# Layer norm from per-tile statistics with the router scores inside it, and a token list built from bf16 compares in two halves

## The edit

The constants' stage is gone: its loads and fills stand inside layer 0's norm, the tokens' loads first, then the inputs of lambda and the router's weights. The norm takes bn_stats of each tile (count, mean and sum of squares of the even and of the odd elements), ScalarE centres the tiles, and each quarter starts when its own load is in. The scores are multiplied within the norm, one group of four tiles behind the transposes. The masks are made in the norm, and the stack copies are shared between ScalarE (11) and GpSimd (5). The list's one-hot operands are bf16, each compared in one operation for 8 columns; since bf16 can't hold a token's number, its row (0 to 127, by ScalarE) and its tile (0 to 31, by GpSimd) are multiplied in apart and added up in one matrix multiply of 144 columns, and VectorE joins the two at the end.

```diff
@@ -51,86 +52,71 @@
+def load_tokens(sp, R, D):
+    for c in range(4):
+        sp.dma_start(R.x[:, c * 8:(c + 1) * 8, :], D["L0_attn_x"].rearrange("(t p) d -> p t d", p=P)[:, c * 8:(c + 1) * 8, :]).then_inc(R.x_in[c], 16)
+
+
+def load_small(sp, R, D, K):
+    for t, name in enumerate(("L0_attn_lambda_q1", "L0_attn_lambda_k1", "L0_attn_lambda_q2", "L0_attn_lambda_k2")):
+        sp.dma_start(K.lam4[0:1, t, :], D[name]).then_inc(K.lam_loads, 16)
+    sp.dma_start(R.wr[0][:], D["L0_ffn_Wg"]).then_inc(R.wr_in, 16)
+    sp.dma_start(R.wr[1][:], D["L1_ffn_w_router"]).then_inc(R.wr_in, 16)
...
+def lambda_on_vector(nc, R, K, dve):
+
+    lam4, lam_sum, row = K.lam4, K.lam_sum, K.lam_row_t
+    dve.wait_ge(K.lam_loads, 16 * 4)
+    nc.vector.tensor_tensor(lam4[0:1, 0, :], lam4[0:1, 0, :], lam4[0:1, 1, :], ALU.mult).then_inc(K.lam_chain, 1)
...
@@ -207,69 +195,112 @@
...
+            def moments(c):
+                if layer == 0:
+                    dve.wait_ge(R.x_in[c], 16)
+                for t in range(c * TC, (c + 1) * TC):
+                    last = nc.vector.bn_stats(stats[:, t, :], R.x[:, t, :])
+                link(last)
+                mean_of = [stats[:, cs[c], i] for i in (1, 4)]
+                parts = [stats[:, cs[c], i] for i in (2, 5)]
+                nc.vector.tensor_tensor(within[:, cs[c]], parts[0], parts[1], ALU.add)
+                nc.vector.tensor_tensor(spread[:, cs[c]], mean_of[0], mean_of[1], ALU.subtract)
+                link(nc.vector.tensor_tensor(away[:, cs[c]], mean_of[0], mean_of[1], ALU.add))
+                nc.vector.tensor_scalar(away[:, cs[c]], away[:, cs[c]], -0.5, None, ALU.mult).then_inc(away_ready, 1)
+                nc.vector.tensor_tensor(spread[:, cs[c]], spread[:, cs[c]], spread[:, cs[c]], ALU.mult)
+                link(nc.vector.tensor_scalar(within[:, cs[c]], within[:, cs[c]], 1.0 / C, EPS, ALU.mult, ALU.add))
+                nc.vector.scalar_tensor_tensor(out=var[:, cs[c]], in0=spread[:, cs[c]], scalar=0.25, in1=within[:, cs[c]],
+                                               op0=ALU.mult, op1=ALU.add).then_inc(var_ready, 1)
 
             def scale(c):
                 dve.wait_ge(rstd_ready, c + 1)
+                dve.wait_ge(centred, c + 1)
                 nc.vector.tensor_tensor(xn[:, cs[c], :], xn[:, cs[c], :], wide(rstd[:, cs[c]]), ALU.mult).then_inc(xn_ready, 1)
 
...
+        @block.gpsimd
+        def _(pool):
+            if layer == 0:
+                fill_constants(nc, R, K, pool)
+            if layer == 0:
+                cut_masks(nc, R, pool, K)
+            for c in range(CH):
+                pool.wait_ge(var_ready, c + 1)
+                nc.gpsimd.tensor_tensor(rstd[:, cs[c]], var[:, cs[c]], R.half[:], ALU.pow).then_inc(rstd_ready, 1)
+                if layer == 0 and c == 0:
+                    place_masks(nc, R, K)
+
         @block.sync
         def _(sp):
+            if layer == 0:
+                load_tokens(sp, R, D)
+                load_small(sp, R, D, K)
             load_weights(sp, R, D, layer, 0)
+            if layer == 0:
+                spread_masks(sp, R, K)
             for c in range(CH):
                 sp.wait_ge(xn_ready, c + 1)
...
-            for c in range(CH):
-                act.wait_ge(centred, c + 1)
-                if c:
...
+                act.wait_ge(away_ready, c + 1)
+                for t in range(c * TC, (c + 1) * TC):
+                    last = nc.scalar.activation(xn[:, t, :], R.x[:, t, :], ACT.Identity, bias=away[:, t:t + 1])
+                last.then_inc(centred, 1)
+                if c:
+                    evacuate(2 * c - 2)
+                    evacuate(2 * c - 1)
+            evacuate(GROUPS - 2)
+            evacuate(GROUPS - 1)
...
+            if layer == 0:
+                pe.wait_ge(K.cut, 7)
+                pe.wait_ge(K.lam_chain, 7)
+                nc.tensor.matmul(R.ps[:, 7, 0:HEADS], R.ones[0:1, :], K.lam_row_t[0:1, :], start=True, stop=True).then_inc(K.lam_chain, 1)
+
+            def logits(i):
+                pe.wait_ge(evacuated, i + 1)
+                for t in range(4 * i, 4 * i + 4):
+                    last = nc.tensor.matmul(R.ps[:, LOGITS_BANK, t * EXPERTS:(t + 1) * EXPERTS], R.xnT[:, t * P:(t + 1) * P], R.wr[layer][:],
+                                            start=True, stop=True)
+                last.then_inc(R.scored, 1)
+
+            for i in range(GROUPS):
                 pe.wait_ge(xn_ready, (4 * i) // TC + 1)
                 if i >= 4:
                     pe.wait_ge(evacuated, i - 3)
                 for j in range(4):
                     last = nc.tensor.transpose(R.ps[:, i % 4, j * P:(j + 1) * P], xn[:, 4 * i + j, :], R.ident[:])
                 last.then_inc(turned, 1)
...
+def spread_masks(sp, R, K):
+
+    sp.wait_ge(K.masks_cut, K.n_cut + 16)
...
@@ -353,59 +402,54 @@
...
+        place_b = bf("place_b", [P, TOPK * NT])
+        tile_b = bf("tile_b", [P, TOPK * NT])
+        CHUNK = 8
+        CHUNKS = TOPK * NT // CHUNK
+        RING = 4
+        at_place = [bf(f"at_place{q}", [P, CHUNK, P]) for q in range(RING)]
+        at_tile = [bf(f"at_tile{q}", [P, CHUNK, TILES]) for q in range(RING)]
+        numbers = [bf(f"numbers{q}", [P, CHUNK, 2, TILES]) for q in range(RING)]
...
+        def fill_stack(copy, i):
+
+            buffer, t = R.stack[i // 4], i % 4
+            rows = R.fixed[:, 2 * layer + t % 2, :].unsqueeze(1).broadcast_to([P, SLOTS, SEQ])
+            copy(buffer[:, :, t, :], rows)
 
         @block.gpsimd
         def _(pool):
             if layer == 0:
-                n_cut[0] = build_masks(nc, R, pool, fine, fixed, masks_cut)
-
...
+            for c in range(CHUNKS):
+                pool.wait_ge(tile_chunks, c + 1)
+                if c >= RING:
+                    pool.wait_ge(used_chunks, c - RING + 1)
+                js = slice(c * CHUNK % NT, c * CHUNK % NT + CHUNK)
+                nc.gpsimd.tensor_tensor(numbers[c % RING][:, :, 1, :], at_tile[c % RING][:], R.tile_of[:, js].unsqueeze(2).broadcast_to([P, CHUNK, TILES]),
+                                        ALU.mult).then_inc(block_chunks, 1)
...
+                R.attn_loads = load_for_attention(nc, sp, R, D)
             load_weights(sp, R, D, layer, 4)
             load_biases(sp, R, D, layer)
+            if layer == 0:
+                sp.wait_ge(R.attn_in, 16 * R.attn_loads)
...
             for c in range(CHUNKS):
-                if c in BY_POOL:
-                    pe.wait_ge(pool_chunks, BY_POOL.index(c) + 1)
-                else:
-                    pe.wait_ge(dve_chunks, BY_DVE.index(c) + 1)
-                pe.wait_ge(tile_chunks, c + 1)
+                pe.wait_ge(place_chunks, c + 1)
+                pe.wait_ge(row_chunks, c + 1)
+                pe.wait_ge(block_chunks, c + 1)
                 for i in range(CHUNK):
-                    last = nc.tensor.matmul(R.ps[:, 3, 0:TILES], at_place[c % 4][:, i, :], at_tile[c % 3][:, i, :],
+                    last = nc.tensor.matmul(R.ps[:, 3, 0:2 * TILES], at_place[c % RING][:, i, :], numbers[c % RING][:, i, :, :].rearrange("p k t -> p (k t)"),
                                             start=(c == 0 and i == 0), stop=(c == CHUNKS - 1 and i == CHUNK - 1))
                 last.then_inc(used_chunks, 1)
...
             if layer == 0:
-                act.wait_ge(masks_spread, 16 * 7)
-            for buffer in R.stack:
-                for t in range(4 if layer == 0 else 1):
-                    rows = R.fixed[:, 2 * layer + t % 2, :].unsqueeze(1).broadcast_to([P, SLOTS, SEQ])
-                    nc.scalar.copy(buffer[:, :, t, :], rows)
+                for i in (0, 1, 2, 4, 5, 6, 8, 9, 10, 12, 13):
+                    fill_stack(nc.scalar.copy, i)
+            else:
+                for i in range(0, 16, 4):
+                    fill_stack(nc.scalar.copy, i)
             act.wait_ge(gap_ready, 1)
             nc.scalar.activation(gap[:], gap[:], ACT.Exp).then_inc(gap_exp, 1)
+            for c in range(CHUNKS):
+                act.wait_ge(tile_chunks, c + 1)
+                if c >= RING:
+                    act.wait_ge(used_chunks, c - RING + 1)
+                nc.scalar.activation(numbers[c % RING][:, :, 0, :], at_tile[c % RING][:], ACT.Copy, scale=R.row_of[:, 0:1]).then_inc(row_chunks, 1)
 
...
@@ -482,32 +525,30 @@
...
             link(nc.vector.tensor_tensor(flat(place[:]), R.ps[:, 1, 0:NT * E], flat(upto[:]), ALU.add))
+            link(nc.vector.tensor_tensor(slots[:], place[:], bases[:].unsqueeze(1).broadcast_to([P, NT, E]), ALU.add))
+            for k in range(TOPK):
+                link(nc.vector.tensor_tensor(picked[:], onehot[k][:], slots[:], ALU.mult))
+                link(nc.vector.tensor_reduce(slotf[:, k, :], picked[:], AX.X, ALU.add))
+            link(nc.vector.tensor_copy(sloti[:], slotf[:].rearrange("p k t -> p (k t)")))
+            nc.vector.tensor_scalar(placei[:], sloti[:], P - 1, None, ALU.bitwise_and)
```

(207 more changed lines are left out.)

33 lines of the change are left out of this document (9 added, 24 removed).

## The program it belongs to

```python
xn = layernorm(x)                       # mean and variance over the 128 features of a token
probs = softmax(xn @ Wg)                # 8 experts; layer 1 uses the router's scores alike
topv, topi = top_k(probs, 2)            # the two best experts of each token
gates = topv / sum(topv)
pos = cumsum(one_hot(topi)) - 1         # place of the token within its expert
keep = pos < cap                        # layer 0 only
g = silu(sum over the two of gate * expert_mlp(xn))   # 128 -> 512 -> 128
x = x + attention(xn) * g               # 16 sequences of 256 tokens, 16 heads
```

## Where the time went without the edit

| what | value |
|---|---|
| median of 3 runs | 1466.48 us (1461.51 to 1468.99) |
| the profiled execution | 1462.16 us, span 1460.3 us |
| busy over the span | PE 1147.6 (79%), DVE 833.3 (57%), ACT 780.2 (53%), POOL 636.6 (44%) |
| layer 0: constants, norm, router | 0 to about 112 us |
| layer 0: experts, then attention | from about 112 us |
| layer 1: norm and router | to about 915 us, then experts and attention |
| granted TensorE clock, stretches 0:116, 116:420, 420:600, 600:846, 846:920, 920:1200, 1200:1460 | 1.00, 0.91, 0.95, 0.86, 0.50, 0.88, 0.84 |
| PE busy in 116:846 and 920:1460 | 601.4 and 446.9 us |
| one quarter of the norm (from one sum over x to the next) | 6.27 us |
| other rates | POOL copies 128x256 f32 in 433 ns and multiplies 128x256 f32 in 728 ns; 16 stack copies of 1.9 us on ACT in layer 0's router |

### Its profile

How to read it: one execution, slowest core, us unless ns; L and a number is a source line. 1 busy time by engine, 2 the same in 40 slices (tenths; PEclk the granted TensorE clock), 3 DMA queues, 4 the chain that set the end, 5 groups by cost and what they waited for, 6 DMA issues and landing times. The chain is left out here.

```text
span 1460.3 us, 38358 instructions
## 1 busy us (share of the span) xinstructions
PE 1147.6 (79%) x12504; PEld 864.0 (59%) x12504; DVE 833.3 (57%) x1690; ACT 780.2 (53%) x1820; POOL 636.6 (44%) x950
## 2 busy tenths in 40 slices
PE   1578999488889788889887157899957788888785
PEld 1478999355555555556554156799935455555553
DVE  5285666377776576777741338466635555555641
ACT  2254555227677677677765130455524555555553
POOL 2356555012545455545554315566502233434434
PEclk9999999669999999999998555899967888878888
DMA  5401222131223222232200240122211122222210
GB/s 144 116 13 53 67 65 65 50 96 50 58 74 76 55 53 57 57 79 71 53 18 8 72 116 1 51 67 66 65 43 49 49 60 54 56 60 56 53 42 26
DMA packets 144614, 86.42 MB, mean 59 GB/s; under 512 B 16546, under 2 KB 138036, under 8 KB 144468
## 3 DMA queue, kind: packets, MB, share of 16 engines
q1 hardware_dynamic: 135828, 66.72, 17.4%
q0 software_dynamic: 8640, 17.71, 4.9%
HBM read 30.06 MB, written 15.60 MB: 31 GB/s over the span
## 5 line engine op out<-in xcount | busy, mean ns | idle before, releaser
L1382 DVE TENSOR_REDUCE at_maxima<-ps 128x2 f32<-128x512 f32 (+1 forms) x576 | 375.8, 686 | 267.2 <-PE ps L1075 239.9
L1271 ACT ACTIVATE at_probs<-ps 128x512 f32<-128x512 f32 x576 | 324.7, 598 | 120.3 <-PE ps L1075 98.0
L1074 PE MATMUL ps<-tables 64*128 64x256 bf16 (+1 forms) x2304 | 236.6, 266 | 139.0 <-DVE at_maxima L1382 51.0
L1075 PE MATMUL ps<-stack 62*128 62x256 bf16 (+3 forms) x3072 | 275.2, 261 | 1.5 <-issue 1.5
L1074 PEld LDWEIGHTS ps<-tables 64*128 64x128 bf16 x2304 | 93.9, 97 | 247.1 <-issue 212.2
L675 ACT ACTIVATE ex_hid<-ps,ex_w 128x128 f32<-128x128 f32 x568 | 162.0, 370 | 128.9 <-PE ps L648 99.8
L604 POOL DMA_INDIRECT ex_rows<-xn_rows,ex_ids_now x142 | 154.9, 1091 | 105.4 <-PE ps L639 61.6
L1075 PEld LDWEIGHTS ps<-stack 62*128 62x128 bf16 (+1 forms) x3072 | 170.5, 101 | 13.9 <-issue 1.0
L708 DVE COPY ex_w<-weights 128x1156 f32 x142 | 112.0, 789 | 104.2 <-issue 103.1
L963 POOL DMA_INDIRECT at_chosen_y<-list_out,at_slot x128 | 136.0, 1062 | 55.4 <-issue 29.3
L648 PE MATMUL ps<-ex_rowsT,ex_w 128*128 128x128 f32 x1136 | 155.8, 281 | 0.2
(11 more groups left out here) (181 smaller groups left out, 1591.0 us busy)
## 6 DMA issues: line engine op xcount, KB each, us to landing
stack<-at_pieces SPq DMA_DIRECT2D x192, 128.0 KB, 2.7
stack<-at_pieces SPq DMA_DIRECT2D x192, 64.0 KB
list_out<-ex_result SPq DMA_DIRECT2D x142, 64.0 KB
weights<-in_L_w SPq DMA_DIRECT2D x4, 1024.0 KB, 5.6
weights<-in_L_w SPq DMA_DIRECT2D x16, 256.0 KB, 6.4
xn_rows<-xn SPq DMA_DIRECT2D x8, 512.0 KB, 3.2
ex_rows<-xn_rows,ex_ids_now POOLq DMA_INDIRECT x142
x<-in_L_attn_x SPq DMA_DIRECT2D x4, 512.0 KB, 6.1
```

The costliest lines, as they stand in the source:

```text
L1074: return nc.tensor.matmul(fine(bank, j), R.eye[tile, j, :], mask[tile], start=(j == 0), stop=True, skip_group_check=(j > 0))
L1075: return nc.tensor.matmul(bank[:, j - 2, :], left(j - 2)[tile], right(j - 2)[tile], start=False, stop=True, skip_group_check=True)
L1271: nc.scalar.activation(probs[:, (n // 3) % 2, n % 3, i * 512:(i + 1) * 512], t_bank[i], ACT.Exp, scale=SCALE).then_inc(t_free, 1)
L1382: nc.vector.tensor_reduce(by_half[:, h0:h0 + heads, a], s_bank[i].rearrange("p (m k) -> p m k", k=P * (late + 1)), AX.X, ALU.max).then_inc ...
```

## Expected

Two serial stretches, norm's start to first expert fetch in each layer, bound the change. Norm and scores 26 and 19.5 us, list 10 and 11, sum 67, less 6 for later stages: 1,405 us, range 1,388 to 1,424.

## On the chip

Faster: a run takes 3.1% less time than it did.

The changed kernel takes 1422.65 us (median of 4 runs, 1421.72 to 1423.27) against 1467.74 us of the kernel before on the same chip: ratio 0.9693, 95% interval [0.9648, 0.9738]. It is faster by about 45 us. The profiled execution took 1422.16 us, with a span of 1419.9 us and a granted clock of 0.88.

What follows compares the result with a forecast made beforehand.

Steps and rivals of the forecast that it cites:

- the norm's new arithmetic: Norm: per-tile statistics with centring on ScalarE cut a quarter's cadence from 6.3 to about 4.4 us, gaining 7.5 us.
- the idle time behind the attention loads' issue: Layer 0, ahead of the scores: the 8 us in which TensorE stood idle leave the path; layer 1 has none.
- the scores' 13.8 us: Score matmuls moved into the norm: all but the last group's 1.7 us hides there, gaining 12 us.
- The term that failed: the list: Logits to list: bf16 leaves few TensorE passes and VectorE bounds it; gains 10 us in layer 0, 11 in layer 1.
- The forecast's sum for layer 0: List, layer 0: 27.6 us of fp32 passes give way to 15 us of VectorE chunks plus later arithmetic; gain 10 us.
- ScalarE's stack copies: Table fills on ScalarE: they delay layer 0 by some 3 us.
- VectorE's arithmetic behind the list: After the list's chunks: owner, slot and gate arithmetic that hid before now adds 4 to 6 us.
- The later stages: Expert and attention stages: 6 us taken off the gain, as the granted clock may fall when TensorE has rested less.

## Afterwards

### Why the prediction was right in direction and too high in gain

The forecast was 1,405 us, 61 us less; 1422.65 us was measured, 45 less, near the top of the range of 1,388 to 1,424. The mechanism held: the first fetch of each layer waits for the list, and what norm and router lose comes off the end. In the profiles these stages lost 43.5 us of 66.5 forecast, while the whole span lost 40.4. Of the 23 us that are missing, 16 lie between the logits and the list, and 7 ahead of the logits.

- **Main cause of the gain: the norm, and with it the logits, end earlier.** From the norm's start to the logits' copy, layer 0 fell from 50.6 to 28.0 us (its start moved 1.0 us later, as forecast), layer 1 from 43.6 to 26.8: 38.4 us together with that 1.0 us taken off, of 45.5 forecast. With the scores put back behind the norm these stretches were 34.2 and 33.0 us. So most of it does not come from the scores: the norm's new arithmetic gives 10.6 us in layer 1 (7.5 forecast), and layer 0 gains 16.4 us, of which 7.0 are the idle time behind the attention loads' issue (TensorE waited 7.97 us ahead of the scores before, and 0.93 in that run; 8 forecast). No run takes the parts of the new arithmetic apart. The scores inside the norm bring the logits 6.2 us forward in each layer.
- **The scores were not hidden to the last group.** The forecast let 12 of the scores' 13.8 us disappear in the norm. It counted VectorE's pace alone, forecast at 4.4 us a quarter (3.6 measured). With the scores in it TensorE has 2.45 us of work for each of eight groups, 19.6 us, and became what bounds the norm: it ends 8.7 us behind the last scaling. With the scores put back TensorE stood idle for only 4.1 us between the transposes of layer 1's norm, and the move won 6.2 us where 12 were forecast.
- **The term that failed: the list.** The forecast had it gain 10 us in layer 0 and 11 in layer 1. From logits to list, layer 0 went from 48.4 to 49.0 us and layer 1 from 46.3 to 40.7: a loss of 0.6 and a gain of 5.6. TensorE's fp32 passes did go (64 multiplies took 8.9 us instead of 27.6). But a chunk of the list (eight columns: on VectorE one compare for the block and one for the place, on GpSimd the product with the tile numbers) took 2.75 us and not the 1.9 us of the two compares. The forecast let GpSimd's product run beside them at close to the same pace. It took turns with them: the block compare took 0.76 us alone and 1.70 us behind a product. With the product left out a chunk took 1.80 us and each layer 7.6 us less (1407.95 us in all, against the 1,405 forecast). With the product on VectorE itself, more work on the busier engine, a chunk took 2.47 us. The forecast's sum for layer 0 was also loose: 30.8 us less 15, less 4 to 6, and less 3 for ScalarE's stack copies leave 7 to 9 us and not 10.
- **The same again, not foreseen at all:** GpSimd's five stack copies, 2.0 us each, ran while VectorE picked the experts in layer 0. From the logits' copy to the chosen experts it took 11.7 us instead of 5.5. With the copies moved into the norm it took 5.5 us again and the first fetch came 6.2 us earlier. In layer 0 this ate what the scores inside the norm had won: with them put back, the copies ran under the scores, and the first fetch of layer 0 came at the same 92.01 us. No row ties the two sizes together, 6.2 us each; that they agree looks like chance.
- **ScalarE's stack copies** were to delay layer 0 by 3 us. They ended at 61.3, ahead of the first chunk at 62.9, and delayed nothing, because the picks were late. In the run with GpSimd's copies moved into the norm the first chunk came at 56.8, ahead of ScalarE's last copy (61.3), and still nothing was delayed: VectorE's chunks kept their 2.75 us, as the ring of four buffers let it run ahead.
- **VectorE's arithmetic behind the list**, forecast at 4 to 6 us, took 6.6 us in layer 0 (84.0 to 90.6) and 4.4 in layer 1. In each layer 0.9 us of it is once more the wait for the last product: the first operation there has one tensor input and took 1.23 and 1.13 us instead of 0.28 and 0.19 in the run without the product.
- **The later stages** were to give back 6 us by a lower clock. Their granted clock is 0.92 in layer 0 and 0.86 in layer 1, before and after alike, and they took 1,255.9 us before and 1,258.9 after. In the four experiments the same stages took 1,252.7 to 1,263.5 us, so that 3 us is within their scatter. No give-back is shown, and none is excluded at that size.

The Trainium skill, "SBUF — State Buffer", "Who interferes with whom", says that a VectorE instruction with two inputs in on-chip memory and a GpSimd instruction that reads it exclude each other for a whole instruction, and that reductions never contend. The traces agree: 0.42 us operations with two inputs took up to 2.00 us beside 2.0 us copies, reductions kept 0.42.

### What to carry to other kernels

Before work is given to GpSimd, look at what VectorE does in those microseconds: where its operations have two tensor inputs, the two engines' times add up, and a pace is their sum and not the larger one (1.80 us of compares and 0.95 of the product here). One tensor input is no safe sign either: here a compare with a constant and a cast were held up too, while the sums and bn_stats were not. An operation whose duration varies in the trace of the kernel before gives the effect away, as the power on GpSimd did here, at 1.68 and 2.55 us. Work moved into another stage is hidden about as far as its own engine stood idle there; sum that engine's work in the new stage first. Off-path copies belong where the engine that they block is idle or waits for a third, as here under the scores or the transposes.

### What the runs showed of the hardware that was not expected

- The exclusion goes both ways and is seen in the records as a longer operation, not as idle time: GpSimd's 576-element bf16 product shows as 2.06 us every time, of which 1.0 us lies behind the end of VectorE's place compare; VectorE's 0.42 us operations show as 1.2 to 2.0 us. Busy time is no measure of work here.
- Two operations with one tensor input were held up as well, by 0.95 and 0.94 us: the compare of 128x256 f32 with the capacity (1.23 us behind a product, 0.28 without one) and a cast of 128x64 (1.13 and 0.19).
- bf16 alone made the broadcast compare no faster: 1,024 elements took 1,213 ns in bf16 and 1,214 ns in fp32.
- Eight bn_stats of 128 elements took 1.63 us together, 0.2 us each, in place of two sums of 1.22 us with a square on ScalarE between them.
